# Other orders of work, loads, PSUM banks and counters in a small vision tower on one core

**Trace summary.** How to read it: one execution, slowest core, us unless ns; L and a number is a source line. 1 busy time by engine, 2 the same in 40 slices (tenths; PEclk the granted TensorE clock), 3 DMA queues, 4 the chain that set the end, 5 groups by cost and what they waited for, 6 DMA issues and landing times.

```text
span 64.8 us, 1333 instructions
## 1 busy us (share of the span) xinstructions
PE 60.8 (94%) x389; PEld 52.6 (81%) x389; DVE 50.1 (77%) x162; ACT 33.1 (51%) x109; POOL 26.2 (40%) x72
## 2 busy tenths in 40 slices
PE   5999999999999999999999999999999999999900
PEld 3658899999999999985778887879879888888900
DVE  0025999798799899798945898989898989688850
ACT  0622897398899888878685323572132330030000
POOL 4000002809558952048825248738828382000000
PEclk9999999999999999999999999999999999999996
DMA  0899999999800000000000000002002002002002
GB/s 0 188 419 404 354 395 404 328 402 422 326 15 0 0 5 5 0 0 10 0 0 0 0 0 0 0 0 77 0 0 82 1 0 86 0 0 81 0 0 81
DMA packets 3157, 6.62 MB, mean 102 GB/s; under 512 B 338, under 2 KB 1614, under 8 KB 3150
## 3 DMA queue, kind: packets, MB, share of 16 engines
q1 hardware_dynamic: 2718, 5.72, 24.7%
q10 hardware_dynamic: 432, 0.82, 3.5%
HBM read 5.91 MB, written 0.63 MB: 101 GB/s over the span
## 4 chain that ended last, share of the span: by engine, by line
PE 88%; DMA 6%; DVE 1%; issue 0%; DVEq 0%
PE bank L695 17%; PE bank L697 16%; PE bank L696 16%; DMA wl_raw<-w_and_x 6%; PE bank L716 5%; PE bank L798 4%; PE bank L739 3%; PE bank L827 3%; PE bank L741 3%; PE bank L742 3%; PE bank L822 3%; PE bank L808 2%; PE bank L764 2%; PE bank L834 2%; DVE acc L675 1%; PE bank L782 1%
## 5 line engine op out<-in xcount | busy, mean ns | idle before, releaser
L695 PE MATMUL bank<-ew_hi,xn_hi 128*128 128x512 f32 (+5 forms) x52 | 19.1, 368 | 0.0
L675 DVE SCALAR_TENSOR_TENSOR acc<-bank,scaled,acc 128x256 f32<-128x256 f32 (+1 forms) x35 | 15.9, 479 | 2.5 <-ACT acc L532 0.9
L697 PE MATMUL bank<-ew_hi,xn_lo 128*128 128x512 f32 (+5 forms) x52 | 17.8, 342 | 0.0
L696 PE MATMUL bank<-ew_lo,xn_hi 128*128 128x512 f32 (+5 forms) x52 | 17.8, 342 | 0.0
L697 PEld LDWEIGHTS bank<-ew_hi,xn_lo 128*128 128x128 f32 (+1 forms) x52 | 9.5, 183 | 1.4
L695 PEld LDWEIGHTS bank<-ew_hi,xn_hi 128*128 128x128 f32 (+1 forms) x52 | 9.6, 184 | 1.1
L696 PEld LDWEIGHTS bank<-ew_lo,xn_hi 128*128 128x128 f32 (+1 forms) x52 | 9.6, 184 | 0.7
L408 POOL TENSOR_SCALAR var_eps<-moments 128x1 f32<-128x1 f32 (+1 forms) x10 | 2.8, 277 | 11.4 <-DVE moments L548 11.0
L403 POOL TENSOR_TENSOR ew_lo<-ew_raw,ew_hi 128x256 fp32r<-128x256 f32 (+1 forms) x7 | 5.4, 780 | 4.4 <-ACT ew_hi L444 4.4
L410 POOL TENSOR_TENSOR rstd<-var_eps,minus_half 128x1 f32<-128x1 f32 (+1 forms) x10 | 5.9, 592 | 0.8
L444 ACT CAST ew_hi<-ew_raw 128x512 fp32r<-128x512 f32 (+2 forms) x10 | 5.3, 537 | 0.2 <-DMA ew_raw<-expert_w 0.2
(11 more groups left out here) (113 smaller groups left out, 147.9 us busy)
## 6 DMA issues: line engine op xcount, KB each, us to landing
ew_raw<-expert_w SPq DMA_DIRECT2D x3, 512.0 KB, 10.1
x_raw<-x_t SPq DMA_DIRECT2D x3, 384.0 KB, 7.6
wl_raw<-w_and_x ACTq DMA_DIRECT2D x1, 488.0 KB, 6.2
wl_raw<-w_and_x SPq DMA_DIRECT2D x1, 488.0 KB, 5.4
wqkv_raw<-wqkv_in SPq DMA_DIRECT2D x1, 384.0 KB, 7.2
out<-acc SPq DMA_DIRECT2D x3, 128.0 KB
late<-late_in SPq DMA_DIRECT2D x1, 317.0 KB, 7.9
ew_raw<-expert_w SPq DMA_DIRECT2D x1, 264.0 KB, 8.5
```

What stands on the lines that cost most here:

```text
L675: nc.vector.scalar_tensor_tensor(out=acc[0:n, chain, t, :], in0=bank_of("y", y)[0:n, at:at + D], scalar=scaled[0:n, t, e:e + 1], in1=befor ...
L695: nc.tensor.matmul(out_ap, stat_hi, mov_hi, start=start, stop=False)
L696: nc.tensor.matmul(out_ap, stat_hi, mov_lo, start=False, stop=False)
L697: return nc.tensor.matmul(out_ap, stat_lo, mov_hi, start=False, stop=stop)
```

**Old kernel.**

| | before |
|---|---|
| median of three runs | 66.86 us |
| the profiled execution, its own time | 66.59 us |
| span of its trace | 64.8 us |
| granted TensorE clock, mean of the span | 0.992 |
| PE busy | 60.8 us, 94% |
| PE weight load busy | 52.6 us, 81% |
| DVE busy | 50.1 us, 77% |
| ACT busy | 33.1 us, 51% |
| POOL busy | 26.2 us, 40% |

**Computes.**

```python
def tower(x):
    h = concat(cls_tok, class_token, patches(x) @ W_lin.T + b_lin) + position   # (16, 38, 256), patches of 768 numbers
    n = layernorm(h)
    q, k, v = n @ Wq.T + bq, n @ Wk.T + bk, n @ Wv.T + bv                        # head of 128, causal
    h = h + softmax(causal(q @ k.T) * 128 ** -0.5) @ v @ Wo.T + bo
    n = layernorm(h)
    g = softmax(n @ gate_w + gate_b)                                             # 8 experts
    w = g * (g >= 0.1);  w = w / sum(w)
    return h + sum(w[:, e] * (n @ expert_w[e] + expert_b[e]) for e in range(8))
```

**Patch.** SyncE issues the first two pieces of `wl`; ScalarE issues the identity (with the biases), then the last two pieces, then the rows. There are 13 constant matmuls in place of 16. `y_done` and `y_added` become one counter for each tile, and the orders of TensorE, VectorE and ScalarE mix expert work of several tiles: some of the experts of tiles 0, 1 and 2 now stand near the end. ScalarE multiplies the gate's output by the negative reciprocal deviation (`scale_l`), which VectorE did in `logits`. `BANK_USE` and the division of the splits among the three engines are new.

```diff
     "sync": (
-        "load_wl.0 load_wl.2 load_rows.0 load_x.2 load_wqkv.0 load_x.3 load_late.0 load_x.4 load_onehot.0 "
-        "load_eb.0 load_ew.0 load_ew.1 load_ew.2 load_ew.3 load_ew.4"),
+        "load_wl.0 load_wl.1 load_x.2 load_wqkv.0 load_x.3 load_late.0 load_x.4 load_onehot.0 load_eb.0 "
+        "load_ew.0 load_ew.1 load_ew.2 load_ew.3 load_ew.4"),
     "tensor": (
...
-        "warm_up.10 warm_up.11 warm_up.12 warm_up.13 warm_up.14 warm_up.15 embed_raw.0 embed_raw.1 "
-        "embed1_hi.0 embed1_lo.0 embed_raw.2 embed1_hi.1 embed_raw.3 embed1_lo.1 embed1_hi.2 embed_add.0 "
...
-        "expert.25 bias.2 expert.26 gated.8 gated.9 expert.27 expert.28 expert.29 expert.32 turnw.3 expert.33 "
-        "bias.3 expert.34 expert.35 expert.36 expert.37 expert.38 expert.39 turnw.4 expert.42 bias.4 "
-        "expert.43 expert.44 expert.45 expert.46 expert.47 expert.48 expert.49 expert.50 expert.51"),
+        "warm_up.10 warm_up.11 warm_up.12 embed_raw.0 embed_raw.1 embed1_hi.0 embed1_lo.0 embed_raw.2 "
+        "embed1_hi.1 embed_raw.3 embed1_lo.1 embed1_hi.2 embed_hi.0 embed_add.0 embed_hi.1 embed1_lo.2 "
...
+        "expert.26 turnw.3 expert.27 bias.3 expert.42 expert.35 expert.43 expert.36 turnw.4 expert.37 bias.4 "
+        "expert.8 expert.28 expert.9 expert.18 expert.19 expert.44 expert.29 expert.45 expert.38 expert.39 "
+        "expert.46 expert.47 expert.48 expert.49 expert.50 expert.51"),
     "scalar": (
-        "load_wl.1 load_wl.3 load_turn.0 wl_hi.1 x1_hi.0 wl_hi.2 x1_hi.2 wl_hi.3 onehot.0 bv.0 x_hi.0 x_hi.1 "
...
+        "load_turn.0 load_wl.2 load_wl.3 load_rows.0 bv.0 wl_hi.1 x1_hi.1 wl_hi.3 x1_hi.2 x_hi.0 onehot.0 "
...
     "vector": (
...
-        "add_y.20 add_y.21 pick.4 merge.2 add_y.22 add_y.23 add_y.24 add_y.25 add_y.26 add_y.27 add_y.28 "
-        "add_y.29 merge.3 add_y.30 add_y.31 add_y.32 add_y.33 merge.4 add_y.34 add_y.35 add_y.36 add_y.37 "
-        "add_y.38 add_y.39"),
...
+        "add_y.21 add_y.25 add_y.26 add_y.27 merge.2 add_y.32 add_y.28 add_y.22 add_y.29 merge.3 add_y.33 "
+        "add_y.7 merge.4 add_y.15 add_y.34 add_y.23 add_y.35 add_y.30 add_y.36 add_y.31 add_y.37 add_y.38 "
+        "add_y.39"),
...
-        biased, acc_ready, y_done, y_added = sem("biased"), sem("acc_ready"), sem("y_done"), sem("y_added")
+        biased, acc_ready = sem("biased"), sem("acc_ready")
+        y_done = [sem(f"y_done{t}") for t in range(TILES)]
+        y_added = [sem(f"y_added{t}") for t in range(TILES)]
...
-                sp.wait_ge(y_added, EXPERTS * (t + 1))
+                sp.wait_ge(y_added[t], EXPERTS)
...
+                elif stage == "scale_l":
+                    n = SLOTS_OF[i]
+                    act.wait_ge(gated_done, i + 1)
+                    act.wait_ge(minus_rstd_ready, i + 1)
+                    nc.scalar.activation(raw_logits[0:n, i, :], bank_of("y", FIRST_Y[i])[0:n, 0:EXPERTS], ACT.Copy,
+                                         scale=minus_rstd[0:n, i:i + 1]).then_inc(raw_logits_ready, 1)
...
                 elif stage == "logits":
                     n = SLOTS_OF[i]
-                    dve.wait_ge(gated_done, i + 1)
-                    dve.wait_ge(minus_rstd_ready, i + 1)
-                    nc.vector.tensor_scalar(raw_logits[0:n, i, :], bank_of("y", FIRST_Y[i])[0:n, 0:EXPERTS],
-                                            minus_rstd[0:n, i:i + 1], None, ALU.mult).then_inc(raw_logits_ready, 1)
                     dve.wait_ge(raw_logits_ready, i + 1)
...
                     if e == 0:
-                        dve.wait_ge(gated_done, t + 1)
+                        dve.wait_ge(raw_logits_ready, t + 1)
...
                     else:
-                        dve.wait_ge(y_done, y - t)
+                        dve.wait_ge(y_done[t], y - FIRST_Y[t])
...
-                            dve.wait_ge(y_added, i if e > MERGE_AT[t] else i - 1)
+                            dve.wait_ge(y_added[t], e if e > MERGE_AT[t] else e - 1)
```

More of the change, by code:

```diff
@@ L83 @@
     "sync": (
-        "load_wl.0 load_wl.2 load_rows.0 load_x.2 load_wqkv.0 load_x.3 load_late.0 load_x.4 load_onehot.0 "
-        "load_eb.0 load_ew.0 load_ew.1 load_ew.2 load_ew.3 load_ew.4"),
+        "load_wl.0 load_wl.1 load_x.2 load_wqkv.0 load_x.3 load_late.0 load_x.4 load_onehot.0 load_eb.0 "
+        "load_ew.0 load_ew.1 load_ew.2 load_ew.3 load_ew.4"),
     "tensor": (
         "warm_up.0 warm_up.1 warm_up.2 warm_up.3 warm_up.4 warm_up.5 warm_up.6 warm_up.7 warm_up.8 warm_up.9 "
[13 rows of a table removed]
-    "scalar": (
[9 rows of a table removed]
-    "vector": (
[12 rows of a table removed]
[13 rows of a table added]
+    "scalar": (
[9 rows of a table added]
+    "vector": (
[12 rows of a table added]
     "gpsimd": (
-        "rstd1.0 rstd1.1 ew_lo.0 rstd1.2 rstd1.3 ew_lo.6 ew_lo.1 rstd1.4 ew_lo.2 ew_lo.9 rstd2.0 weights.0 "
-        "rstd2.1 ew_lo.14 ew_lo.15 weights.1 rstd2.2 rstd2.3 weights.2 rstd2.4 weights.3 weights.4"),
+        "x1_lo.1 rstd1.0 rstd1.1 rstd1.2 ew_lo.2 rstd1.3 ew_lo.3 rstd1.4 ew_lo.0 ew_lo.1 ew_lo.6 rstd2.0 "
+        "ew_lo.9 weights.0 rstd2.1 weights.1 rstd2.2 rstd2.3 rstd2.4 weights.2 weights.3 weights.4 ew_lo.14 "
+        "ew_lo.15"),
 }
 BANK_USE = (
[8 rows of a table removed]
[8 rows of a table added]
 )
@@ L650, in _ @@
                     n = SLOTS_OF[i]
-                    dve.wait_ge(y_added, EXPERTS * i + MERGE_AT[i])
+                    dve.wait_ge(y_added[i], MERGE_AT[i])
                     nc.vector.tensor_tensor(acc[0:n, 0, i, :], acc[0:n, 0, i, :], acc[0:n, 1, i, :],
@@ L673, in _ @@
                         else:
-                            dve.wait_ge(y_added, i if e > MERGE_AT[t] else i - 1)
+                            dve.wait_ge(y_added[t], e if e > MERGE_AT[t] else e - 1)
                     nc.vector.scalar_tensor_tensor(
                         out=acc[0:n, chain, t, :], in0=bank_of("y", y)[0:n, at:at + D], scalar=scaled[0:n, t, e:e + 1],
-                        in1=before, op0=ALU.mult, op1=ALU.add).then_inc(y_added, 1)
+                        in1=before, op0=ALU.mult, op1=ALU.add).then_inc(y_added[t], 1)
         @block.tensor
@@ L685, in take_bank @@
                     if last == "y":
-                        pe.wait_ge(y_added, EXPERTS * Y_OF[j][0] + Y_OF[j][1][-1] + 1)
+                        pe.wait_ge(y_added[Y_OF[j][0]], Y_OF[j][1][-1] + 1)
                     elif last != "warm_up":
@@ L866, in _ @@
                     if c == DC - 1:
-                        ins.then_inc(gated_done if stage == "gated" else y_done, 1)
+                        ins.then_inc(gated_done if stage == "gated" else y_done[t], 1)
 def kernel(**inputs):
```

**After the run.** New time over old: 1.0113, so slower.

The changed kernel took 67.92 us (median of 13 runs, 67.13 to 68.52), against 66.86 us (66.74 to 67.00): ratio 1.0113, 95% interval 1.009 to 1.0136, so 0.9% to 1.4% slower. The profiled execution took 68.05 us, its span is 66.3 us, 1.5 us more than before.

The account below looks back on a forecast made before the run. The prediction took TensorE to bound the kernel from first real matmul to last; gains of 0.2 us at the start and 0.5 us at the end took 66.86 us to about 66.15 us, range 65.3 to 67.1 us.

Parts of the forecast that it names:

- TensorE bounds the kernel: Whole kernel: TensorE sets the time from its first real matmul to its last, with one wait listed, 0.8 us.
- the mixing of tiles in the middle gives nothing: Between 4.40 and 61.62 us: the amount of work stays the same, so mixing tiles hardly gains and can only open waits.
- the end becomes 0.5 us shorter: End: one VectorE addition remains behind the last matmul, where six ran back to back and finished 1.07 us after; 0.5 us gained.
- the first piece lands some 0.4 us sooner: Start: the first piece of weights shares the queues with the small identity at first, not a second piece; 0.4 us sooner.
- 13 constant matmuls then suffice: Start: 13 constant matmuls, 0.22 us each, end at about 3.7 us instead of 4.3 and don't hold up the first piece.
- the start gains 0.2 us: Start: net gain of 0.2 us from the earlier first piece, after the loss to TensorE's slow pace.
- gives back about half: Start: more work at the slow pace (four raw matmuls in 1.74 us, later 1.06) loses about half the gain.
- The strongest way to the other side: Unready inputs or banks, or a pause prolonging the start's slow pace, add 1.1 us of waits: 67.3 us; slower: chance 0.19.

**Why the prediction was wrong.**

The main cause of the slowdown is at the start: with 13 constant matmuls in place of 16 and the second piece of weights at 5.45 us in place of 4.5, TensorE stood idle between its first matmuls, and it stayed at the half pace of its start (0.21 us for 256 columns, in place of 0.12) until 9.7 us; in the kernel before the full pace begins at 5.7 us. With the idle gap filled by five constant matmuls, and nothing else undone, 67.92 us became 67.19; with 16 constant matmuls in place of 13, and nothing else undone, 67.21. Taking three constant matmuls from the kernel before, and nothing else, cost 1.5 us (68.26 against 66.79). The second cause is late loads, of the second piece and of the rows: with 16 constant matmuls and all loads put back (and one step of ScalarE that reads the identity moved behind the rows again) the kernel took 66.57 us, and was 0.5% faster than before (ratio 0.9953, 0.9932 to 0.9973). Which of the two late loads costs how much was not measured.

Point by point:

- That TensorE bounds the kernel and the mixing of tiles in the middle gives nothing: right. From the first product of the low parts for tile 2 to the end of the last matmul it takes 50.8 us in both kernels (61.62 - 10.46 - 0.35 and 63.63 - 12.80; the 0.35 us are three matmuls that the new order puts ahead of that product). Scaling the gate on ScalarE and counting by tiles cost TensorE nothing there either.
- That the end becomes 0.5 us shorter, with one addition of VectorE behind the last matmul: right in mechanism and size, 0.51 us behind it in place of 1.07.
- That the first piece lands some 0.4 us sooner, that 13 constant matmuls then suffice, and that the start gains 0.2 us: this term of the sum failed. The piece did land sooner, by 0.7 us (3.7 for 4.4), but the start lost 2.0 us (in the profiled execution, 68.05 us). I followed the first piece alone. The change put the second piece, which was first in ScalarE's queue and landed at 4.5 us, behind the first piece on SyncE's queue; it landed at 5.45 us, and TensorE had one raw product to do until then. I counted the slow pace as a fixed loss that falls on whatever is done first, "gives back about half". It is no fixed loss: with idle time at the start it lasted 4 us longer (to 9.7 us in place of 5.7).
- The strongest way to the other side was named, "the pause after 13 constant matmuls prolongs the slow pace", but priced at 67.3 us, and slower got a chance of 0.19. The kernel before with 13 constant matmuls shows the size of that pause alone: 1.5 us.

The 2.0 us lost at the start can be split by where the first low product of tile 2 starts: 12.80 us after the change, 11.82 with the gap filled, 11.37 with the old loads and 16 constant matmuls, and 10.81 in the kernel before if it had the three matmuls ahead. So 1.0 us went with the pace and 0.45 with the late second piece and rows. The order of the steps matters: the full pace makes TensorE wait for the table made from the late rows, which the half pace hid, and in the kernel before, whose rows are early, taking three constant matmuls away cost 2.0 us by the start of the same product (12.44 against 10.46 us). The last 0.55 stays with the new orders at the start: TensorE begins the two groups of high products for tile 2 right behind two splits of ScalarE (at 9.41 and 10.32 us, the splits end at 9.36 and 10.27). That order was not put back alone, so this part is read from the trace and not shown by a run.

The late load has one more reading. With the second piece on ScalarE's queue behind the small identity (65.5 KB) it landed at 5.5 us as well, so the choice of queue doesn't decide it; in both kernels it is second in its queue. The Trainium skill, "DMA: Bandwidth & Descriptors", section "Issuing engines are not separate DMA queues", says that transfers issued by different engines run on the same 16 DMA engines and interleave. The trace agrees in that the first piece gained 0.7 us when the other queue no longer began with a big piece, and the second piece paid 0.9 us.

**What to carry to other kernels.**

In this kernel the constant matmuls ahead of the data had to last until the data fed TensorE almost without a gap; the first piece's landing is not the end of that stretch if the second one is almost two microseconds behind. When loads are put in another order, write down when each of the first pieces lands, not the first alone, and try two pieces that are needed one after the other at the heads of two queues, as the kernel before had them. A gain at the end of a kernel (0.5 us here) is worth keeping apart from a loss at its start: put back one end and measure.

**What the runs showed of the hardware.**

In the kernel before, with 13 constant matmuls, an idle stretch of 0.8 us ahead of the first real matmul kept TensorE at half pace until 9.8 us, 4 us longer than without it; in the changed kernel 0.58 us ahead of the second raw product went with half pace until 9.7 us, while 0.26 us there, after 16 constant matmuls, did not in the profiled execution (all three by the waits view; 1.0, 0.8 and 0.5 us by the spacing). The price of the short pause is not the pause itself: three matmuls of 0.2 us fewer cost 1.5 us.

The windows view of the granted clock doesn't show this. For the kernel after it gives for each stretch its length, the busy time and count of PE, PEld, DVE, ACT and POOL, then the granted clock, the share of the DMA engines and their GB/s:

```profile
6.00:8.00 2.00, 2.00 (x9) 1.85 (x8) 1.97 (x4) 0.15 (x2) 0.80 (x1) 1.00 1.04 403
10.00:12.00 2.00, 2.00 (x16) 1.87 (x15) 1.40 (x4) 1.88 (x5) 0.00 (x0) 1.00 1.05 396
```

It reads 1.00 in both, with 9 and 16 matmul rows. The trace's own records of the granted clock tell why: the first one of the kernel after begins at 9.68 us, with the full clock, and that of the kernel before at 5.68 us; the view counts a stretch without a record as full clock. These are the times at which the spacing halves. With 13 constant matmuls in the kernel before the first record begins at 9.81 us, with 16 in the changed kernel at 5.15 us. With the gap filled, and with the old loads and 16 constant matmuls, the trace has no record at all. So the pace has to be read from the start of one matmul to the start of the next: 256 columns in 0.21 us are the lower level, 1.2 GHz, and 0.12 us belongs to the upper one, 2.4 GHz. The Trainium skill, "TensorE: Matmul & The Clock Gate", section "Wait — 56ns, not 53.3ns?", gives the spacing of back-to-back matmuls as columns over 1.2 GHz while cold, and as columns over 2.4 GHz and about 2.5 ns more once warm. An estimate from it for 256 columns is 213 and 109 ns; the trace agrees with the first and is some 10 ns above the second.

The pace at the start probably also explains much of the spread. The kernel after took 67.13 to 68.52 us from run to run (13 runs); with the gap filled it took 67.12 to 67.37 us (5 runs), with the loads all as changed. Its fastest runs equal those with the gap filled, as if the full pace had come early in them; only one execution of each kernel has a trace, so this isn't shown.
